# A graph layer on one core: the setup in another order

### What does this kernel compute?

```python
h = layer_norm(x) * gamma + beta
summed = segment_sum(h[src], dst); cnt = segment_sum(1, dst)
out = relu((summed / max(cnt, 1)) @ W_l.T + b_l + h @ W_r.T) + x
return layernorm(x + out)            # no gamma, no beta
```

### What was edited?

The sum of the weights no longer waits for the list places. The four terms of the places are added on VectorE into one (three new additions), and one set of products transposes it instead of four; both, the places and their transposes, come in round 1. The violations are worked out in round 0 and their sum is taken in its second step. The branch comes after round 1, the left weights are made in rounds 2 to 5 instead of 0 to 3, the scatters run in rounds 2 to 85 instead of 0 to 83. The fold's transposes begin with the first half of the weights. TensorE gets 26 more transposes whose result nobody reads. The two bias products write 128 rows instead of one. Two loads of rows move ahead of the branch.

```diff
-    GROUP_ROUNDS = range(SCATTERS)
+    LEFT = 2
+    GROUP_ROUNDS = range(2, 2 + SCATTERS)
...
-        one_or_two, not_more = (T[0:P, 2, i, 0:C] for i in range(PAIR))
+        one_or_two, not_more = T[0:P, 2, 0, 0:C], sb("not_more", [P, C])
...
+            b_load(Step(5, NG))
+            b_load(Step(6, NG))
...
-            for i in range(3):
-                v.scalar_tensor_tensor(out=place[:, i, :], in0=seen[:, i, :], scalar=shift[:, i:i + 1],
-                                       in1=listed[:, i, :], op0=ALU.add, op1=ALU.mult).then_inc(s_place, 1)
+            def places_begun():
+                for i in range(3):
+                    ins = v.scalar_tensor_tensor(out=place[:, i, :], in0=seen[:, i, :], scalar=shift[:, i:i + 1],
+                                                 in1=listed[:, i, :], op0=ALU.add, op1=ALU.mult)
+                link(ins)
+            def places_added():
+                dve.wait_ge(s_out, 1)
+                v.tensor_tensor(place[:, 2, :], place[:, 2, :], not_more[:, :], ALU.add)
+                link(v.tensor_tensor(place[:, 0, :], place[:, 0, :], place[:, 1, :], ALU.add))
+                v.tensor_tensor(place[:, 0, :], place[:, 0, :], place[:, 2, :], ALU.add).then_inc(s_place, 1)
...
-                violations_counted()
                 dve.wait_ge(s_bias, 2)
...
-                    if 0 <= q < KC:
-                        weights_left_low(q)
+                    if LEFT <= q < LEFT + KC:
+                        weights_left_low(q - LEFT)
...
                 if q == 0:
-                    step_b(first, None, flag_copied, None, None, None, None)
-                else:
-                    step_b(first, None, sources_scaled, None, selected, None, counts_inverted)
+                    step_b(first, None, None, None, violations_begun, None, violations_counted)
+                    step_b(second, None, None, None, None, flag_copied, None)
+                    return
+                if q == 1:
+                    step_b(first, None, None, None, None, None, places_begun)
+                    step_b(second, None, None, None, None, None, places_added)
+                    return
...
-            violations_begun()
-            for q in range(-1, 1):
+            for q in range(-1, 2):
                 one_round(q)
...
+            def warmed(times):
+                for _ in range(times):
+                    m_.transpose(chunk(PR[1], 0), ident[:, :], ident[:, :])
...
+            warmed(16)
             pe.wait_ge(s_seen, 1)
...
+            warmed(10)
-            pe.wait_ge(s_out, 1)
-            pe.wait_ge(s_place, 3)
-            field_columns(3, [(not_more, same)] + [(place[:, i, :], same) for i in range(3)])
+            def places_transposed():
+                pe.wait_ge(s_flag, 1)
+                pe.wait_ge(s_place, 1)
+                field_columns(3, [(place[:, 0, :], same)])
...
-                pe.wait_ge(s_wsum, 2)
-                for k, bank in enumerate(SUM_BANKS):
-                    for o in range(KC):
...
+                for h in range(2):
+                    pe.wait_ge(s_wsum, h + 1)
+                    for k, bank in enumerate(SUM_BANKS):
+                        for o in range(PAIR * h, PAIR * (h + 1)):
...
-                    flag_summed()
                     transposed_rows()
...
                         tile(t)
+                        if t == 0 and s.at == 1:
+                            flag_summed()
...
+                if q == 1:
+                    places_transposed()
```

More of the change, by code:

```diff
@@ L221, in gnn_kernel @@
         W_BANKS = (PS + PR, PL + PT[::-1])
-        SUM_BANKS, FIELD_BANKS = PL + PR, PS + PT
-        SEEN_BANK, FLAG_BANK = PL[0], PS[1]
+        SUM_BANKS, FIELD_BANKS = PL + PR, PS + PT[0:1] + PS[1:2]
+        SEEN_BANK, FLAG_BANK = PL[0], PS[0]
         s_w = [sem(f"weights_in{i}") for i in range(2)]
@@ L318, in prologue_over @@
         def prologue_over(eng):
[L320 to L337, removed]
+            eng.wait_ge(b_bn, 2 * 7)
+            eng.wait_ge(b_var, 2 * 7)
+            eng.wait_ge(b_sd, 6)
+            eng.wait_ge(b_rs, 6)
+            eng.wait_ge(b_nm, 6)
+            eng.wait_ge(b_zn, 2 * 6)
+            eng.wait_ge(b_T, 5)
+            eng.wait_ge(b_hi, 5)
+            eng.wait_ge(b_lo, 5)
+            eng.wait_ge(b_z, 4)
+            eng.wait_ge(b_t, 3)
+            eng.wait_ge(b_y, 3)
+            eng.wait_ge(b_ybn, 2 * 3)
+            eng.wait_ge(b_yvar, 2 * 3)
+            eng.wait_ge(b_ysd, 2)
+            eng.wait_ge(b_yrs, 2)
+            eng.wait_ge(b_ynm, 2)
+            eng.wait_ge(b_out, 2)
+            eng.wait_ge(s_wlo, KC)
+            eng.wait_ge(s_rec, 3)
+            eng.wait_ge(s_fieldp, 4)
             eng.wait_ge(s_tail, 16)
-            for i in range(5):
-                eng.wait_ge(b_ld[i], 16)
+            for i in range(UNROLL):
+                eng.wait_ge(b_ld[i], 16 if i else 32)
         def when_fast(eng, fast, general):
@@ L430, in one_round @@
                         b_store_sums(s.plus(-1))
-                    if s.plus(5).exists():
+                    if q and s.plus(5).exists():
                         b_load(s.plus(5))
@@ L1001, in one_round @@
                 if q == 0:
-                    step_b(first, None, flag_copied, None, None, None, None)
-                else:
-                    step_b(first, None, sources_scaled, None, selected, None, counts_inverted)
+                    step_b(first, None, None, None, violations_begun, None, violations_counted)
[5 more added lines that the diff above has]
+                    return
+                step_b(first, None, sources_scaled, None, selected, None, counts_inverted)
                 step_b(second, total, None, low_parts_of_window, rectified_window, next_source_stats, window_ends)
@@ L1010, in _ @@
             gamma_halved()
-            violations_begun()
-            for q in range(-1, 1):
+            for q in range(-1, 2):
                 one_round(q)
             def fast():
-                for q in range(1, LAST):
+                for q in range(2, LAST):
                     one_round(q)
@@ L1156, in raw_weights @@
                     a.activation(Y[:, k // PAIR, k % PAIR, :], SUM_BANKS[k][:, :], ACT.Identity).then_inc(s_raw, 1)
-                records(3)
             def folded_high(k):
@@ L1263, in high_part @@
                 def high_part():
-                    if 0 <= q < KC:
-                        weights_left_high(q)
+                    if LEFT <= q < LEFT + KC:
+                        weights_left_high(q - LEFT)
                     if selecting.exists():
@@ L1298, in one_round @@
                     return
+                if q == 2:
+                    records(3)
                 step_b(first, root_of_sources, nothing, sources, root_of_window, out_of_window)
@@ L1302, in _ @@
             raw_weights()
-            for q in range(FIRST, 1):
+            for q in range(FIRST, 2):
                 one_round(q)
             def fast():
-                for q in range(1, LAST):
+                for q in range(2, LAST):
                     one_round(q)
@@ L1402, in weights_folded @@
             def weights_folded():
-                pe.wait_ge(s_wsum, 2)
-                for k, bank in enumerate(SUM_BANKS):
-                    for o in range(KC):
-                        last = m_.transpose(chunk(bank, o), chunk(T[:, o // PAIR, o % PAIR, :], k), ident[:, :])
-                    last.then_inc(s_wT, 1)
+                for h in range(2):
+                    pe.wait_ge(s_wsum, h + 1)
+                    for k, bank in enumerate(SUM_BANKS):
+                        for o in range(PAIR * h, PAIR * (h + 1)):
+                            last = m_.transpose(chunk(bank, o), chunk(T[:, h, o % PAIR, :], k), ident[:, :])
+                        if h:
+                            last.then_inc(s_wT, 1)
                 pe.wait_ge(s_first, 1)
@@ L1412, in weights_folded @@
                     pe.wait_ge(s_raw, k + 1)
-                    m_.matmul(PS[1][0:1, :], bcol[:, k:k + 1], Y[:, k // PAIR, k % PAIR, :], start=k == 0, stop=False)
+                    m_.matmul(PS[1][:, :], wide(bcol[:, k:k + 1], LANES), Y[:, k // PAIR, k % PAIR, :], start=k == 0, stop=False)
             def bias_added():
-                m_.matmul(PS[1][0:1, :], ones[0:1, 0:1], blrow[0:1, :], start=False, stop=True).then_inc(s_bias, 1)
+                m_.matmul(PS[1][:, :], ones[0:1, :], blrow[0:1, :], start=False, stop=True).then_inc(s_bias, 1)
             def weights_left(k):
@@ L1420, in weights_left @@
                     pe.wait_ge(s_folded, KC + 1)
+                    if k:
+                        pe.wait_ge(s_rec, 4)
                 else:
@@ L1439, in transposed_rows @@
                         if n.at == 0:
-                            pe.wait_ge(s_rec, 4)
+                            pe.wait_ge(s_rec, 3)
                         for t in range(PAIR):
@@ L1504, in one_round @@
                 step_b(first)
```

(4 more changed lines are left out.)

### What does the profiler show before the change?

One profiled execution on the slowest core, in us unless ns is written; L12 is line 12 of the kernel. 1 busy time (PEld: TensorE's weight loads), 2 busy tenths in 40 slices (PEclk: granted clock), 3 DMA queues, 4 the chain that ended last, 5 costly groups with the idle time before them and its releaser, 6 DMA issues.

```text
span 1665.8 us, 30184 instructions
## 1 busy us (share of the span) xinstructions
PE 1612.3 (97%) x7894; PEld 1319.5 (79%) x7894; DVE 1568.0 (94%) x4200; ACT 1251.2 (75%) x2071; POOL 1076.0 (65%) x1184
## 2 busy tenths in 40 slices
PE   5999999999999999999999999999999999999984
PEld 3788888888788888888888888888888888888863
DVE  7888899999999999999999999999999999999984
ACT  3688877787878787787878777787877777787852
POOL 0556777777777777777777777777777772322242
PEclk9999999999999999999999999999999999999987
DMA  3678888888888978888888888888888887778662
GB/s 130 170 228 254 253 242 244 249 255 261 253 258 260 270 234 266 260 260 263 265 259 257 269 255 257 255 267 256 260 268 253 271 260 265 258 254 271 230 215 72
DMA packets 147557, 409.14 MB, mean 246 GB/s; under 512 B 47601, under 2 KB 47979, under 8 KB 147382
## 3 DMA queue, kind: packets, MB, share of 16 engines
q1 hardware_dynamic: 99556, 311.65, 55.8%
q0 software_dynamic: 46768, 95.52, 23.4%
q10 hardware_dynamic: 1058, 0.01, 0.0%
HBM read 181.64 MB, written 231.22 MB: 248 GB/s over the span
## 4 chain that ended last, share of the span: by engine, by line
PE 90%; DVE 5%; ACT 2%; issue 2%; DMA 0%; POOLq 0%; SPq 0%; DVEq 0%; ACTq 0%
PE pR L1358 11%; PE pR L1361 11%; PE pR L1357 11%; PE pT L1429 10%; PE pL L1361 10%; PE pL L1358 10%; PE pL L1357 10%; PE pA L1357 5%; PE pA L1358 5%; PE pA L1361 5%; PE pA L1429 2%; DVE z_T_lo L757 1%; DVE z_src L882 1%; DVE z_src L837 0%; ACT z_src L1228 0%
## 5 line engine op out<-in xcount | busy, mean ns | idle before, releaser
L509 POOL DMA_INDIRECT dense_edges<-rec_stage x504 | 612.5, 1215 | 221.4 <-issue 185.2
L1172 ACT ACTIVATE z_rows<-x_rows,xst_rs_nm 128x511 f32<-128x511 f32 x392 | 296.9, 805 | 107.8 <-DVE xst_rs_nm L724 106.8
L1357 PE MATMUL pL<-ws_hi,z_T_hi 128*128 128x512 f32 x784 | 318.6, 406 | 4.7 <-DVE ws_lo L695 4.7
L1357 PE MATMUL pR<-ws_hi,z_T_hi 128*128 128x512 f32 x784 | 317.8, 405 | 0.0
L1358 PE MATMUL pL<-ws_lo,z_T_hi 128*128 128x512 f32 x784 | 311.3, 397 | 0.0
L1358 PE MATMUL pR<-ws_lo,z_T_hi 128*128 128x512 f32 x784 | 310.3, 396 | 0.0
L1172 ACT ACTIVATE out_rows<-y_rows,yst_rs_nm 128x512 f32<-128x512 f32 x392 | 297.1, 810 | 0.0
L748 DVE BATCH_NORM_STATS2 yst_bn<-y_rows 128x6 f32<-128x512 f32 x392 | 270.4, 690 | 6.8
L753 DVE BATCH_NORM_STATS2 xst_bn<-x_rows 128x6 f32<-128x512 f32 x392 | 263.9, 673 | 1.3 <-issue 1.3
L1188 ACT ACTIVATE z_T_hi<-pT 128x1024 fp32r<-128x1024 f32 x196 | 200.1, 1021 | 84.3 <-PE pT L1429 83.7
L757 DVE TENSOR_TENSOR z_T_lo<-pT,z_T_hi 128x1024 fp32r<-128x1024 f32 x196 | 237.3, 1210 | 4.0 <-ACT z_T_hi L1188 4.0
(11 more groups left out here) (174 smaller groups left out, 2756.7 us busy)
## 6 DMA issues: line engine op xcount, KB each, us to landing
pass_b_sums<-sums SPq DMA_DIRECT2D x196, 514.0 KB
x_rows<-in_x SPq DMA_DIRECT2D x196, 512.0 KB, 5.2
result<-out_rows SPq DMA_DIRECT2D x196, 512.0 KB
dense_edges<-rec_stage POOLq DMA_INDIRECT x504
src_rows<-in_x,edge_idx POOLq DMA_INDIRECT x104, 5.4
dst_rows<-in_x,edge_idx POOLq DMA_INDIRECT x93, 4.4
dst_sums<-pass_b_sums,edge_idx POOLq DMA_INDIRECT x93, 5.3
result<-outa_rows,node_idx POOLq DMA_INDIRECT x93
```

Source lines behind the costliest of these rows:

```text
L509: pool.indirect_dma_start(out=dense[:, :], out_offset=bass.IndirectOffsetOnAxis(ap=STG[:, u, j, 3:4], axis=0), in_=STG[:, u, j, 0:3], in_o ...
L1172: return a.activation(to, rows, ACT.Identity, bias=st[4][:, slot, t:t + 1], scale=st[3][:, slot, t:t + 1])
L1357: m_.matmul(bank, chunk(hi, k), w_hi[:, k, :], start=start and k == K_ORDER[0], stop=False)
```

### How fast was the old version?

| | before |
|---|---|
| median of 3 runs | 1669.88 us (1669.84 to 1670.01) |
| profiled execution, time / span | 1667.62 / 1665.8 us |
| TensorE products busy | 1612.3 us (97%) |
| VectorE busy | 1568.0 us (94%) |
| ScalarE busy | 1251.2 us (75%) |
| GpSimd busy | 1076.0 us (65%) |
| mean granted TensorE clock | 0.986 |

### Did it help?

New time over old: 0.9987, so close to no change.

| | before | after |
|---|---|---|
| median | 1668.69 us (1666.56 to 1670.01, 22 runs) | 1666.41 us (1662.62 to 1670.26, 22 runs) |
| ratio after / before | | 0.9987 (95% interval 0.9981 to 0.9992) |
| profiled execution, time / span | 1667.62 / 1665.8 us | 1667.47 / 1665.7 us |
| TensorE / VectorE busy | 1612.3 / 1568.0 us | 1615.2 / 1570.0 us |

The kernel is 2.3 us faster by the medians, 0.13%. The first three runs of before, 1669.88 us, lay above its later median. The two profiled executions are of equal length, so the start and the end of this pair of traces are read separately.

A forecast was written before the change was run, and what follows sets the result against it. TensorE was taken to set the pace from the first products to the last rounds, the start being released by VectorE's chain. A lead of 9 us less 8.4 given back left -0.6 us: 1669.3 us, range 1665 to 1673.5.

The forecast's parts named there:

- the 0.2%: The forecast gave 0.53 to a time within 0.2% of before, 0.29 to faster and 0.18 to slower.
- The lead: At the start, the product resumed at 42.10 us should resume near 33 us, about 9 us earlier.
- The violation count: Before the start, the count (2.7 us) and its first half (some 1.9 us) leave VectorE's chain; 4.6 us go into steps.
- The sum given back: In the first rounds, deferred VectorE work plus transposing products less slack: 8.7 + 1.2 - 1.5 = 8.4 us.
- the slack: VectorE's room in the first rounds: 0.76 us of 8, about 1.5 once the left weights' low parts move on.
- The places' products: End of the second round: eight transposing products, some 1.2 us, where no other engine hides them.
- The wait for the places: TensorE waits for the places at the end of the second round, near 4 us.
- the strongest way to be wrong: The wait for the places lets the clock fall; a few microseconds of half speed and a stalled round give 1674 us.
- The end: The last windows wait for the last rows stored, not the scatters, so two rounds' delay should not move the end.

### Why was the prediction near, and where it missed?

The kernel was forecast at 1669.3 us, 0.6 below before; it was measured at 1666.41, 2.3 us below before's own later median (1668.69), within the range and within the 0.2% that had been thought likeliest. The mechanism was the forecast one, an early start that the running rounds mostly take back. That the time came so near is partly luck: the lead and the time given back were both forecast too large, and these misses cancel in part.

**The main cause.** The new order starts the products 7.1 to 8.4 us earlier, and VectorE's deferred work then takes most of that back: TensorE waits 2.58 us at the end of the second round for the list places, 2.9 us more in the steps up to it, and in some executions runs at half clock behind the wait. That this is where it goes is shown by the kernel with the places' work alone spread over the next rounds, one operation to a step, and what hangs on it (transposes, scatters) set later: its trace has no wait for the places and full clock there, and it took 1662.65 us, so 5.5 us gained over before instead of 2.3. From the resumption of the products (35.24 us) to VectorE's last low part of all steps (1586.65 us) it lost 2.9 to 3.3 us against before, 2.8 less than the new kernel did in an execution at full clock, close to the 2.60 us of that execution's wait.

**The lead, forecast at 9 us, was 7.1 to 8.4.** The products resumed at 34.99 and 34.18 us in two traces of the new kernel, against 42.10 and 42.60 before, and not near 33. The violation count had been taken as 4.6 us off VectorE's chain. With the count alone put back in the setup the products resumed at 36.64 us, 1.65 and 2.5 us later. The first half of the count, 1.9 us, had filled time in which VectorE would have waited anyway, as VectorE's timeline of before shows behind it:

```profile
31.55 0.17 DVE L719 RECIPROCAL xst_rs_nm<-xst_sd 128x2 f32<-128x2 f32 x1 [3.15 <-ACT xst_sd L1169]
```

**The sum given back, forecast at 8.4 us, was the mis-sized term.** It is read from the resumption of the products to VectorE's last low part of all steps. In its second trace the new kernel lost there, against the two traces of before, 1588.37 - 34.18 less 1590.22 - 42.10 and less 1591.09 - 42.60, so 6.1 and 5.7 us; in its first trace, with the half clock, 8.8 and 8.4. The rule used was deferred VectorE time less its slack, 8.7 - 1.5 us, and the slack was put too low: TensorE waited 5.4 us, so 3.3 of the 8.7 us were hidden. The places' products took 1.1 us at full clock, as forecast; together that is 6.5 us. Left out of the sum was that before runs at half clock behind its own late resumption, which costs it some 0.8 us that the new order saves (3.26 us from there to the next transposes, with 0.12 us for the flag's sum, against 2.35). The 8.4 us fit only the executions that also lose the clock, which was no part of the sum.

**The wait for the places** was forecast near 4 us, as part of the strongest way to be wrong, and measured at 2.58 and 2.60.

**That way, a fall of the clock behind the wait,** did happen, in one of two traces of the new kernel: the places' eight products took 2.01 us and the transposes behind them 1.92, against 1.11 and 1.06 in the other trace. It made the rounds end 2.7 us later, but that execution ended no slower than before (1667.47 against 1667.62 us), not at the 1674 us named for this case. The Trainium skill, in "TensorE: Matmul & The Clock Gate", section "Wait — 56ns, not 53.3ns?", gives start-to-start times for products of 512 columns of 426.7 ns cold and 215.7 ns warm. The half-clock products here started 0.43 us apart, which agrees, and the full-clock ones 0.23 us apart (33.30 and 33.53 us in the first trace), somewhat more than the page has.

**The end was forecast not to move.** The later scatters did no harm that shows: with the scatters begun another four rounds later, in the kernel with the places spread, the time was the lowest, 1662.65 us. But the stretch behind the last low part is not fixed; it took 75.6 and 76.1 us in before and 73.8 and 75.9 in the new kernel. How much of the 2.3 us comes from there on average is not settled.

### What carries over to other kernels?

Work that is moved out of the start into running rounds isn't free there: count the slack of the engine that does it, per step, and spread the work, one operation to a step, with its consumer some rounds later. An early start that the pacing engine later pays back in one wait was nearly worthless here: the kernel with the places in round 1 (1666.41 us) was no better than the one with the places in the setup (1665.36 us). When two profiled executions are equal and the medians are not, compare them at a fixed point of the program, such as the last step's low part, before reading the end. And trace a kernel twice before a slow stretch is put down to a change: here it moved between executions of one kernel.

### What had not been expected of the hardware

Behind a wait of about 2.6 us at the end of round 1 TensorE ran at half clock in two of four traced executions (places' products 2.01 us behind 2.58 and 2.59 us of wait) and at full clock in the other two (1.11 us behind 2.58 and 2.60 us). The rounds of the same program thus end 2.7 us earlier or later. The spread of the times fits this without proving it: the kernels with that wait spread over 7.6, 7.2 and 5.0 us (22, 11 and 11 runs), and those without it over 3.5 (before, 22 runs), 3.6 and 3.7 us (10 and 11 runs).

In the setup, too, a half-clock stretch falls in different places in executions of one kernel: with 26 extra transposes in front of it the fold took 0.66 us for four transposes and the bias products behind it 5.40 us in one trace, and 1.12 and 3.70 us in the other. Without the extra transposes it was 1.12 and 3.70 us.
